# Last attention of a fused four-layer kernel: another order of its score, block and value products

## The edit

The heads' places, the banks and the order of calls in TensorE's program change. Turn 0 goes ahead of score 7, score 8 is computed with score 7 ahead of the first slot, and each slot computes scores one head further on, so that the fourth has one head only. Turn 2 goes into the fourth slot. The third group's blocks follow at once, before the first values, in banks 7, 4, 0 and 1. The three remaining value groups follow the last blocks back to back, then both sets of turned tokens, into one bank. ScalarE copies turn 2 in place of VectorE. VectorE divides all sixteen heads in one reciprocal and one product. Two zero products of 128 rows (`keep_warm(5, 2)`) go.

```diff
-        ST3_HEADS = (2, 3, 0, 1, 6, 7, 4, 5, 8, 9, 10, 11, 12, 13, 14, 15)
-        ST3_BANK = (4, 5, 6, 7, 4, 5, 6, 7, 4, 5, 6, 7, 0, 3, 4, 5)
-        TURN3 = (6, 4, 0, 2)
-        VALUE3 = (1, 1, 1, 6)
-        TOKEN3, OT3_BANK = (7, 2), 0
+        ST3_HEADS = (3, 0, 1, 2, 7, 4, 5, 6, 8, 9, 10, 11, 12, 13, 14, 15)
+        ST3_BANK = (7, 4, 5, 6, 7, 4, 5, 6, 7, 4, 0, 1, 6, 3, 2, 7)
+        TURN3 = (4, 7, 0, 2)
+        VALUE3 = (5, 5, 5, 1)
+        TOKEN3, OT3_BANK = 0, 3
...
-            for h in range(4, 8):
+            for h in range(4, 7):
                 l3_first((h,))
-                zeros_beside(h)
+                zeros_beside(((h + 2) % G3, (h + 3) % G3), (4 + (h + 2) % G3, 4 + (h + 3) % G3))
             eng.wait_ge(sem("consts3"), 3)
             l3_turn_max(0)
-            keep_warm(5, 2)
-            l3_keys((0, 1), (8, 9))
-            l3_keys((2, 3), (10, 11), 1)
-            l3_keys((4, 5), (12, 13))
-            l3_keys((6, 7), (14, 15))
-            l3_turn_max(2)
+            l3_first((7, 8))
+            zeros_beside((1, 2), (5, 6))
+            l3_keys((0, 1), (9, 10))
+            l3_keys((2, 3), (11, 12), 1)
+            l3_keys((4, 5), (13, 14))
+            l3_keys((6, 7), (15,), 2)
+            l3_keys((8, 9, 10, 11))
+            l3_turn_max(3)
             eng.wait_ge(sem("vv"), 2 * G)
             eng.wait_ge(sem("ones_v"), 4)
             l3_values(0)
-            l3_keys((8, 9, 10, 11))
-            l3_turn_max(3)
+            l3_keys((12, 13, 14, 15))
             l3_values(1)
-            l3_keys((12, 13, 14, 15))
             l3_values(2)
+            l3_values(3)
             l3_tokens(False)
-            l3_values(3)
             l3_tokens(True)
             keep_warm(5, 3)
...
-            for n in range(2, H3):
+            for n in range(2, 6):
+                l3_exp(n)
+            l3_mT(2)
+            for n in range(6, H3):
                 l3_exp(n)
...
-            for h in range(H3 - 1):
+            for h in range(H3):
                 l3_maximum(h)
-            l3_mT(2)
-            l3_maximum(H3 - 1)
             l3_mT(3)
...
             dve.tensor_copy(os3[:, 0:NG3 - 1, :].rearrange("p e q -> p (e q)"), bank(VALUE3[0])[:, 0:(NG3 - 1) * P]).then_inc(sem("os3"), 1)
-            l3_heads(slice(0, NG3 - 1), TOKEN3[0], 1)
             eng.wait_ge(sem("pv3_mm"), NG3)
             dve.tensor_copy(os3[:, NG3 - 1, :], bank(VALUE3[NG3 - 1])[:, (NG3 - 1) * P:T]).then_inc(sem("os3"), 1)
-            l3_heads(slice(NG3 - 1, NG3), TOKEN3[1], 2)
+            eng.wait_ge(sem("ot3_mm"), 2)
+            o = bank(TOKEN3).rearrange("p (h c) -> p h c", c=PAD)
+            did(dve.reciprocal(rc3[:, :], o[:, :, D3]))
+            tt(o3[:, :, :], o[:, :, 0:D3], rc3[:, :].unsqueeze(2).to_broadcast([P, H3, D3]), ALU.mult).then_inc(sem("otok3"), 1)
```

More of the change, by code:

```diff
@@ L745, in l3_tokens @@
             def l3_tokens(last_turn):
-                k = TOKEN3[last_turn]
-                claim(eng, k, "otok3", 1 + last_turn)
+                if not last_turn:
+                    claim(eng, TOKEN3, "otok3", 1)
                 eng.wait_ge(sem("os3"), 1 + last_turn)
                 for e in ((NG3 - 1,) if last_turn else range(NG3 - 1)):
-                    last = pe.transpose(bank(k)[:, tile_cols(e)], os3[:, e, :], ident)
+                    last = pe.transpose(bank(TOKEN3)[:, tile_cols(e)], os3[:, e, :], ident)
                 last.then_inc(sem("ot3_mm"), 1)
@@ L757, in l3_first, with zeros_beside @@
                     l3_score(h).then_inc(sem("s3_mm"), 1)
-            def zeros_beside(h):
-                for g in ((h + 2) % G3, (h + 3) % G3):
+            def zeros_beside(lanes, banks):
+                for g, k in zip(lanes, banks):
                     rows = slice(LANE * g, LANE * g + LANE)
                     for i in range(2):
-                        mm(bank(4 + g).rearrange("p (a q) -> p a q", q=P), zeros[rows, :],
+                        mm(bank(k).rearrange("p (a q) -> p a q", q=P), zeros[rows, :],
                            zeros[rows, :].unsqueeze(1).to_broadcast([LANE, 4, P]))
@@ L795, in _ @@
             claim(eng, OT3_BANK, "oT", G + 1)
-            eng.wait_ge(sem("otok3"), 2)
+            eng.wait_ge(sem("otok3"), 1)
             pe.transpose(bank(OT3_BANK)[:, 0:P], o3[:, :, :].rearrange("p h d -> p (h d)"), ident)\
```

## The computation

```python
def _mha(x, w_qkv, b_qkv, w_ao, b_ao, n_head):      # B, T, D, H = (2, 256, 128, 16) inside;
    ...                                              # here x is (2, 512, 128)
    q = _rope(q.reshape(B, T, n_head, hd)).transpose(0, 2, 1, 3)      # hd = 8
    k = _rope(k.reshape(B, T, n_head, hd)).transpose(0, 2, 1, 3)
    v = v.reshape(B, T, n_head, hd).transpose(0, 2, 1, 3)
    attn = jnp.einsum('bhqd,bhkd->bhqk', q, k) * (1.0 / np.sqrt(hd))
    attn = jax.nn.softmax(attn, axis=-1)
    out = jnp.einsum('bhqk,bhkd->bhqd', attn, v)
    out = out.transpose(0, 2, 1, 3).reshape(B, T, C)
    return out @ w_ao + b_ao
```

## The kernel as it stood

| | us |
|---|---|
| median of 3 runs (lowest to highest) | 132.53 (132.31 to 132.85) |
| the profiled execution's own time | 133.06 |
| span of its slowest core (all cores: 129.5 to 131.2) | 131.2 |
| TensorE busy, of the span | 119.9 (91%) |
| VectorE busy | 90.8 (69%) |
| ScalarE busy | 60.7 (46%) |
| GpSimd busy | 38.9 (30%) |
| TensorE's share of the chain that ended last | 68% |
| VectorE's share of that chain | 17% |

### Profiler output for the unedited kernel

One profiled execution on the slowest core, in us unless ns is written; L12 is line 12 of the kernel. 1 busy time (PEld: TensorE's weight loads), 2 busy tenths in 40 slices (PEclk: granted clock), 3 DMA queues, 4 the chain that ended last, 5 costly groups with the idle time before them and its releaser, 6 DMA issues.

```text
span 131.2 us, 2733 instructions; the slowest of 8 cores (129.5 to 131.2 us)
## 1 busy us (share of the span) xinstructions
PE 119.9 (91%) x1009; PEld 84.2 (64%) x1009; DVE 90.8 (69%) x249; ACT 60.7 (46%) x125; POOL 38.9 (30%) x77
## 2 busy tenths in 40 slices
PE   6997999999889799899998998899899999986892
PEld 2245889997656356667795484479674577764381
DVE  0379699987989999766788689562585978504322
ACT  4219015644885768573741300192126047486150
POOL 1053146852027599402712200440410111100110
PEclk9999999999999999999999999999999999999999
DMA  2999999910000000000000000000000000000000
GB/s 52 230 226 333 316 253 335 329 44 0 0 7 0 0 0 0 0 5 0 2 0 0 2 5 0 0 0 0 0 5 0 0 5 0 5 0 5 0 0 20
DMA packets 2536, 7.15 MB, mean 55 GB/s; under 512 B 236, under 2 KB 1500, under 8 KB 2268
## 3 DMA queue, kind: packets, MB, share of 16 engines
q1 hardware_dynamic: 2380, 6.72, 17.6%
q10 hardware_dynamic: 144, 0.27, 0.7%
HBM read 6.92 MB, written 0.07 MB: 53 GB/s over the span
## 4 chain that ended last, share of the span: by engine, by line
PE 68%; DVE 17%; ACT 5%; issue 4%; DMA 3%; POOL 1%; POOLq 0%; DVEq 0%
PE pp L306 58%; DVE window L1168 4%; DMA wf_sb<-wf 3%; DVE early L1168 3%; PE pp L478 2%; PE pp L385 2%; PE pp L572 1%; DVE early L1532 1%; DVE xn L1174 1%; DVE bsum L1168 1%; ACT early L826 1%; POOL rstd L1012 1%; ACT early L903 1%; PE pp L511 1%; DVE mx L1484 1%
## 5 line engine op out<-in xcount | busy, mean ns | idle before, releaser
L306 PE MATMUL pp<-zeros 128*128 128x512 bf16 (+1 forms) x89 | 22.9, 403 | 1.5 <-POOL zeros L1014 1.0
L1012 POOL TENSOR_TENSOR rstd<-var,mhalf 128x2 f32<-128x2 f32 (+1 forms) x11 | 7.7, 701 | 47.3 <-DVE var L1174 47.3
L826 ACT ACTIVATE hT<-pp,shf,scl 128x256 f32<-128x256 f32 (+1 forms) x11 | 6.1, 555 | 25.9 <-PE pp L478 25.9
L306 PEld LDWEIGHTS pp<-zeros 128*128 128x128 bf16 (+1 forms) x89 | 8.3, 102 | 8.6 <-issue 2.8
L1594 DVE TENSOR_REDUCE nm<-pp 128x1 f32<-128x512 f32 x16 | 10.1, 683 | 3.0 <-PE pp L306 3.0
L990 ACT ACTIVATE window<-pp 128x512 f32<-128x512 f32 x16 | 8.5, 598 | 4.7 <-PE pp L306 4.7
L306 PE MATMUL pp<-hT,w_sb 128*128 128x256 f32 (+1 forms) x48 | 9.9, 353 | 0.0
L306 PE MATMUL pp<-kT,early 32*128 32x128 f32 (+1 forms) x80 | 8.9, 355 | 0.1
L306 PEld LDWEIGHTS pp<-hT,w_sb 128*128 128x128 f32 x48 | 7.5, 190 | 2.3 <-ACT hT L826 1.8
L306 PE MATMUL pp<-early,qT 128*128 128x512 f32 x16 | 7.7, 602 | 0.7 <-ACT early L903 0.7
L892 ACT ACTIVATE gT<-pp,w_sb 128x256 f32<-128x256 f32 x16 | 7.1, 473 | 1.6 <-PE pp L306 1.6
(11 more groups left out here) (230 smaller groups left out, 262.3 us busy)
## 6 DMA issues: line engine op xcount, KB each, us to landing
wm_sb<-wm SPq DMA_DIRECT2D x1, 1290.0 KB, 11.2
w_sb<-w SPq DMA_DIRECT2D x1, 1078.5 KB, 17.8
rw_sb<-rows SPq DMA_DIRECT2D x1, 832.0 KB, 13.4
w_sb<-w SPq DMA_DIRECT2D x1, 790.5 KB, 14.9
early<-adj SPq DMA_DIRECT2D x2, 384.0 KB
w_sb<-w SPq DMA_DIRECT2D x1, 706.0 KB, 18.7
w_sb<-w SPq DMA_DIRECT2D x1, 311.0 KB, 6.3
xT<-xt ACTq DMA_DIRECT2D x1, 266.0 KB, 4.0
```

The source lines that it names most:

```text
L306: return pe.matmul(o, l, r, start=start, stop=stop)
L826: return act.activation(o, i, ACT.Identity, bias=bias, scale=scale)
L1012: return pool.tensor_tensor(o, a, b, op)
```

## A guess before measuring

The prediction took TensorE's fixed serial order of products, and its waits, to bound the stage. It summed 1.3 us gained minus 0.15 us given back to about 1.15 us net, predicting 131.4 us, range 130.8 to 132.3.

## On the chip

| | before | after |
|---|---|---|
| median of 11 runs (us) | 132.62 | 131.89 |
| span of the slowest core (us) | 131.2 | 130.4 |
| first maximum to the residual sum behind the attention, all cores (us) | 21.40 to 21.49 | 20.65 to 20.68 |

A forecast was written before the change was run, and what follows sets the result against it.

The forecast's parts named there:

- TensorE's serial order bounds this stage: Score, block and value products: TensorE works in fixed order; any wait moves all that follows, through one chain to the end.
- Third blocks right behind the fourth slot: Behind the fourth slot: third group's blocks can start at about 111.5 us, where the first value group ran before.
- The last maximum 0.9 us earlier: VectorE's maxima: last reduction at 111.4 us instead of 112.29, with score 8 ahead and only head 15 in the fourth slot.
- 1.3 us gained in TensorE's window: TensorE from 111.57 to 120.14 us: 8.57 us, of which 7.1 work and 1.45 gaps and waits; 1.3 us gained.
- the exponentials ending near 117.4 us: Last exponentials: end near 117.4 us instead of 118.91, about when the last value group wants them.
- the 1.2 us that it took for waiting around the copy: TensorE's window: 1.2 of the 1.45 us of gaps and waits lie around the vector copy and last exponentials.
- The end gives back 0.15 us: Behind the last values: one reciprocal and product for all sixteen heads together grow by 0.15 us.
- The way to the other side: Late third turn or exponentials: TensorE waits unfilled, part of a 1.08 us value group lost, about 133.3 us; slower by over 0.5%: 0.07.

## Looking back

### Why the prediction had the direction right and the gain too large

The main cause of the 0.73 us: the last value group starts 0.91 us earlier, because the third and fourth groups' blocks, and so the last exponentials, come earlier, and nothing but the exponentials stands ahead of it any more. It takes all three parts of the change: the scores one head ahead, the third group's blocks ahead of the first values, and the last value group straight behind the third. With the old end put back the attention took 21.42 to 21.46 us (21.40 to 21.49 before the change, 20.65 to 20.68 after), without the score ahead 21.25 to 21.50 us, with the groups in their old order 21.23 to 21.26 us, and with the new end alone 21.48 to 21.55 us. So with any one part left out at most some 0.2 us of the 0.8 stay, as a wait of TensorE is back: 0.78 us for the copy, 0.95 us for turn 3 (the turning of the fourth group's maxima) or 1.22 us for the exponentials. The scores ahead and the earlier blocks were not tried alone.

- That TensorE's serial order bounds this stage, and that what is gained there reaches the end: right. The stretch shrank by 0.80 us, the time by 0.73 us. Sending score 7 ahead of turn 0 once more moved both the last maximum and the end by 0.14 us.
- Third blocks right behind the fourth slot, since the last maximum comes earlier: the place was right and the reason was not. They start 10.33 us behind the first maximum instead of 11.50; 10.1 was expected. But the last maximum belongs to the fourth group. The third group's maxima were packed at 110.61 us of the trace before the change, 0.8 us before TensorE turned them at 111.41, so it was the order of the calls that held these blocks back. Without the score ahead, and with a later last maximum, they still started at 10.31 us. What waits for the last maximum is turn 3, and with it the fourth blocks.
- The last maximum 0.9 us earlier: this is the step that failed. It came 0.31 us earlier. I priced the score ahead as if it took away VectorE's idle of 0.94 us, and did not follow the same chain one head further. Before, VectorE idled 0.94, 0.27 and 0.24 us ahead of later maxima, 1.45 in all; after, 0.25, 0.63 and 0.38, 1.26 in all, which is 0.19 of the 0.31 us. The rest fits the copy of turn 2, which VectorE no longer makes ahead of the last maximum: with it the last two maxima started 0.74 us apart, and maxima in a row start 0.60 us apart. No run tried that copy by itself. Turn 0 ahead of score 7 made maximum 7 late (0.25 us), and a slot that works one head ahead asks for a bank whose maximum is one later: in the second slot (a slot mixes the blocks of two heads with the scores of others) TensorE stood from 106.86 to 107.40 us between the starting products and the blocks, its weight load waiting 0.51 us for maximum 8. With score 7 ahead of turn 0 again the last maximum came 0.45 us earlier than before the change, still half of what was forecast.
- 1.3 us gained in TensorE's window from the first group behind the slots to the end of the last values, with the exponentials ending near 117.4 us, about when the last values want them: too large. The window shrank from 8.57 to 7.50 us, by 1.07, and it starts 0.16 us later behind the first maximum (10.33 instead of 10.17), so the last values came 0.91 us earlier; the exponentials ended at 117.94. The forecast gave no sum for its 1.3 us, and of the 1.2 us that it took for waiting around the copy, 0.45 was TensorE's own work on three turns. Two waits that it counted as nearly gone are left. TensorE waits 0.36 us for GpSimd ahead of turn 3, and this one hangs on the last maximum: it fell to 0.26 us when the maximum came 0.14 us earlier. And the exponentials, which start behind the fourth blocks and take 2.07 us, end behind the two value groups that cover them (1.96 us), so that the last one waits another 0.35 us. This wait does not hang on the maximum: it was 0.35 us again when the maximum came earlier.
- The end gives back 0.15 us: right, 0.11 (0.91 us gained at the last values, 0.80 at the residual sum). The reciprocal went from 0.18 to 0.26 us and the product from 0.19 to 0.29.
- The way to the other side, late exponentials with no value group left to fill the wait: it exists. With the old order of groups and the new end TensorE stood 1.22 us there, but that kernel took 132.43 us against 132.74 and not the 133.3 us of the forecast, as the turns ahead of the last values were saved at the same time.

"Perfetto Trace Analysis" of the Trainium skill, section Optimization Strategy, advises to look for the gaps on the engine to be improved and for what blocks it there, and adds that a gap that comes again and again can mean too few PSUM buffers. The first half led to the right place. On the second, the gap in the second slot may be such a one: the scores have four banks, and three weight loads of the changed kernel waited 1.2 us in all for maxima (two and 0.6 us before the change). No run here has a fifth bank, so it is not shown that one would close the gap. And a gap read by itself can mislead: the 0.77 us wait for the copy before the change looked removable, and removing it alone left 21.48 to 21.55 us.

### What to carry to other kernels

Ask of every wait what the engine would wait for next if it were gone: write down the second-latest arrival beside the latest. Here the wait of 0.77 us for a copy hid one of 1.21 us for the exponentials, and only the change that moved both paid. When a producer is moved one step ahead, follow its buffer's release one step ahead too, since the idle time moves rather than goes; and do not put an instruction that waits for a slow neighbour in front of work that another engine needs at once. A cut of the trace between two events of one core told differences of 0.14 us apart that runs of 132 us did not.

### What the runs showed of the hardware that was not expected

A maximum's way into TensorE is long beside its work: the reduction of 512 columns takes 0.69 us, and from its start to turn 3 pass 1.40 us (111.91 to 113.31), in which GpSimd computes 0.21 and 0.23 us on four columns and 0.26 us go by between the end of one step and the start of the next (0.05 from VectorE to GpSimd, 0.07 between GpSimd's two steps, 0.14 from GpSimd to TensorE). "VectorE: DVE Perf Modes" of the Trainium skill, section The perf-mode tier table, has `tensor_reduce` in the basic mode only, whatever its operand. The runs hold the one form 128x512 f32 out of PSUM and so do not set one mode against another: all sixteen reductions took 0.68 to 0.69 us. With score 7 ahead of turn 0 VectorE reduced nine of them in 5.67 us; by that, an estimate, all sixteen need about 10 us on VectorE.
